# First attention in pieces of 256 queries, two key blocks to a quad, with values and sums in one PSUM bank

## The chip, the cores and the metric

The kernel runs on one core of one Trainium2 chip. The metric is device time of one execution in microseconds, as the median of several runs. TensorE (PE in the profile, its weight loads PEld), VectorE (DVE), ScalarE (ACT), GpSimd (POOL) and the DMA queue of SyncE (SP) work side by side and meet at semaphores.

## What is computed

Two blocks, each wrapped as x = x + layernorm(block(layernorm(x))), on x of 4 sequences of 1024 tokens by 128 features, in fp32.

```python
# block 1: causal attention, 16 heads of 64, keys and values from a latent of 32
q = x @ Wq;  latent = x @ Wkv_down;  k, v = latent @ Wk_up, latent @ Wv_up
y = softmax(mask(q @ k.T / sqrt(64))) @ v @ Wout
# block 2: causal attention with rotary embedding, 16 heads of 8, then top-2 of 8 experts
q, k, v = heads(layernorm(x) @ Wqkv);  q, k = rope(q), rope(k)
x = x + softmax(mask(q @ k.T / sqrt(8))) @ v @ Wproj
moe = experts of 512 hidden units, capacity 1024 tokens each, gates from layernorm(x) @ Wgate
```

## The kernel before

**The work.** Both attentions take their 16 heads in groups of four. A "group" g is four heads of one sequence, so each attention has 16 of them: g = 0 to 15 (g < FIRST2) is the first attention, 16 to 31 the second. In the first one the key and value weights are absorbed into the queries and the output, so a key row is the 32-wide latent (held in three parts in fp32r, 96 rows, plus two rows that subtract the row maximum) and a value row is the same latent for all heads.

For each group the kernel does:

- *queries* (`queries`, L1072): the absorbed queries, split by VectorE into a high and a low part, and copied by DMA into one of three slots of `stack` (`load1`).
- *max* (`max_scores`, L1087 on TensorE, L1462 on VectorE): scores with queries as rows, for the row maxima alone. A tile is two banks of `tile_ps`, and there are two tiles. VectorE adds the causal mask and takes the maximum. The maxima are turned into rows (L1094, L1480) and stored into `stack` by DMA.
- *score* (`score`, L1106; `exponential`, L914): scores again, with keys as rows and up to 512 queries as columns, into one bank of `score_ps`; ScalarE takes the exponential into `probs`. One such matmul with its exponential is a unit.
- *mask* (L699): on a diagonal block GpSimd zeroes the triangle of a 128 by 128 part for four heads at once.
- *values* and *sums* (`values`, L1123; `sums`, L1132): value rows, and a matrix of ones, by the exponentials. The four heads run side by side in four strips of 32 columns of the array. Each fp32 matmul stands in the trace as two instructions, so a step of four heads shows as x8.
- *drain* (L875): ScalarE copies sums to `sum_inv` and values to `attended`; *flip* (L1142, L1484) turns the sums and takes the reciprocal, *widen* (L703, GpSimd) and *spread* (L1150, L1489) multiply `attended` by it.

A **quad** is four heads of one key block. `QUAD_LIST` has 12 of them for a group: the queries come in two chunks of 512 (BANK), chunk 0 with key blocks 0 to 3, chunk 1 with key blocks 0 to 7. On the diagonal a block only takes the queries from `off` on, so the columns are 512, 384, 256 and 128 (score matmuls never under 256). `probs` has PROBS = 3 slots of a quad each: the exponentials of a quad wait until the values and sums of the quad three before are done.

**PSUM.** Of eight banks, four are the two tiles, three are `score_ps` and one is `value_ps`. During the first attention the third bank of `score_ps` is `sum_ps`, so scores have two banks. When the last drain of the first attention is done, it becomes the third score bank. In the second attention the values carry the sum as a ninth column, and there is no sums step.

**The order.** All engines walk one list, `PLAN.steps`, laid out in Python before the kernel is built. `Plan` keeps a clock for each engine and at each point picks, of the steps that can start, the one for which TensorE idles least. A score's bank is the one that comes free first; its reuse is guarded by the exponential of the unit that used it before (`bank_at`). The values of a chunk's first quad wait for the drain before it (`chunk_free`), a drain waits for the flip before it (`may_drain`, and a wait for `tile_done` in `drain`).

`attended` has a slot for each of the four groups of a sequence. After the fourth, the output projection reads all four (`project`, L1160). The plan therefore holds the last values of chunk 0 of the next sequence's first group until the projection is done:

```python
held = g % GROUPS == 0 and 0 < g < FIRST2 and q == CB - 1 and ("project", g // GROUPS - 1, 1) not in self.passed
```

After each sequence a chain of further steps (two norms, `h`, `qkv`, rotation, `qk`) is laid between those of the following groups; `h` and `qkv` use score banks too (L1170, L1179, drained by L933 and L875), so the profile names the ACT lines of `h_t` and `x_rows` as what such a bank waits for.

## Time and profile before

| | |
|---|---|
| median of 3 runs | 1813.81 us (1812.33 to 1817.2) |
| the profiled execution | 1810.96 us |
| its span, first to last instruction | 1809.2 us |
| mean granted TensorE clock | 0.922 of full |
| TensorE matmul / weight load busy | 1561.8 / 900.5 us |
| VectorE / ScalarE / GpSimd busy | 1170.5 / 817.9 / 358.2 us |

The first attention runs from about 110 to 950 us, the second until about 1550, and the experts and the end take the rest. In a timeline row the first number is when the first of the merged instructions starts and the second how long they last together; a matmul's duration has in it the time for its last column to leave the array, so two neighbours overlap, and the distance from one start to the next is what TensorE spends on it.

### The profile page before, as it was taken

How to read it: one execution, taken by the hardware profiler on the slowest of the kernel's cores; microseconds unless marked ns; L12 is line 12 of the kernel's file. 1: busy time of each engine (PE TensorE's matmuls, PEld its weight loads, DVE VectorE, ACT ScalarE, POOL GpSimd, SP SyncE). 2: the span in 40 equal slices, each digit the busy share in tenths (PEclk: the TensorE clock that was granted, in tenths of full speed). 3: DMA queues.
4: the chain of work that ended last, by engine and by line, in shares of the span. 5: the costliest groups of instructions: out<-in, count | busy, mean ns of one | idle time of the engine just before them, and what ended most of it. 6: DMA issues, size and time to landing. Idle time of an engine off the chain costs nothing. (4 is left out here: it accounts for less than half of the span.)

```text
span 1809.2 us, 28224 instructions
## 1 busy us (share of the span) xinstructions
PE 1561.8 (86%) x9809; PEld 900.5 (50%) x9809; DVE 1170.5 (65%) x3512; ACT 817.9 (45%) x1857; POOL 358.2 (20%) x469
## 2 busy tenths in 40 slices
PE   4789999999999999999999998999999999439930
PEld 3444554545454445555455555554555554328820
DVE  3674666758568566776667878787878873413326
ACT  1125455354435445354554654565544637013312
POOL 1001111012111211013220131122114104035532
PEclk9769999999999999999998998899988989569975
DMA  3311111112112021210111124011101000014441
GB/s 82 70 36 33 31 37 34 25 36 82 36 37 48 2 83 36 48 37 33 53 24 31 35 107 166 19 31 31 26 15 49 20 2 13 21 39 125 118 106 47
DMA packets 69416, 86.18 MB, mean 48 GB/s; under 512 B 12955, under 2 KB 54954, under 8 KB 68761
## 3 DMA queue, kind: packets, MB, share of 16 engines
q1 hardware_dynamic: 65176, 79.07, 16.6%
q0 software_dynamic: 4096, 5.30, 0.9%
q8 instruction: 78, 1.28, 0.3%
q14 instruction: 66, 0.53, 0.1%
HBM read 31.72 MB, written 29.43 MB: 34 GB/s over the span
## 5 line engine op out<-in xcount | busy, mean ns | idle before, releaser
L1462 DVE CUSTOM_DVE_ANT_0 tile_ps<-tile_ps,late_key 128x128 f32<-128x128 f32 (+7 forms) x1024 | 757.5, 782 | 307.2 <-PE tile_ps L1087 302.5
L914 ACT ACTIVATE probs<-score_ps 128x512 f32<-128x512 f32 (+3 forms) x1536 | 671.6, 494 | 613.8 <-PE score_ps L1106 602.5
L699 POOL TENSOR_SCALAR_AFFINE_SELECT probs<-probs 128x512 f32<-128x512 f32 x256 | 166.2, 650 | 976.5 <-ACT probs L914 976.2
L1106 PE MATMUL score_ps<-stack,latent 98*128 98x512 f32 (+2 forms) x768 | 268.5, 403 | 23.9 <-ACT probs L914 17.1
L1087 PE MATMUL tile_ps<-stack,q_all 96*128 96x512 f32 (+2 forms) x768 | 241.8, 406 | 19.2 <-DVE max_of L1462 18.0
L1087 PE MATMUL tile_ps<-latent,stack 96*128 96x512 f32 (+2 forms) x768 | 231.4, 394 | 13.9 <-DVE max_of L1462 9.2
L1106 PE MATMUL score_ps<-q_all,stack 104*128 104x512 f32 (+2 forms) x768 | 233.7, 389 | 2.4 <-ACT probs L914 2.1
L1087 PEld LDWEIGHTS tile_ps<-stack,q_all 96*128 96x128 f32 x768 | 134.2, 206 | 138.5 <-DVE max_of L1462 92.3
L1106 PEld LDWEIGHTS score_ps<-stack,latent 98*128 98x128 f32 x768 | 136.6, 189 | 133.4 <-ACT probs L914 68.5
L1087 PEld LDWEIGHTS tile_ps<-latent,stack 96*128 96x128 f32 x768 | 125.5, 198 | 119.6 <-DVE max_of L1462 89.2
L1106 PEld LDWEIGHTS score_ps<-q_all,stack 104*128 104x128 f32 x768 | 138.7, 200 | 78.3 <-ACT probs L914 56.0
L1123 PE MATMUL value_ps<-probs,latent_rows 128*32 128x512 f32 (+3 forms) x1536 | 164.5, 500 | 3.0 <-ACT attended L875 0.8
L1123 PE MATMUL value_ps<-probs,x_rows 128*9 128x512 f32 (+3 forms) x1536 | 161.8, 493 | 2.9 <-POOL probs L699 1.9
L1132 PE MATMUL score_ps<-probs,ones 128*32 128x512 f32 (+3 forms) x1536 | 159.1, 486 | 0.0
L1462 DVE DVE_READ_ACCUMULATOR2_ANT max_of<- 128x1 f32 x1024 | 145.9, 142 | 0.0
L1132 PEld LDWEIGHTS score_ps<-probs,ones 128*32 128x32 f32 x1536 | 49.4, 110 | 76.0 <-issue 70.5
L720 POOL DMA_INDIRECT token_out<-expert_out,out_at x64 | 62.5, 977 | 78.4 <-DVE expert_out L1716 60.5
L668 POOL DMA_INDIRECT slots_in<-late x64 | 62.9, 982 | 66.0 <-issue 66.0
L976 ACT ACTIVATE hidden<-score_ps,b 128x512 f32<-128x512 f32 x64 | 43.5, 687 | 66.2 <-PE score_ps L1280 66.0
L703 POOL COPY wide_inv<-turn_inv 128x512 f32<-128x512 f32 x32 | 20.5, 640 | 261.2 <-DVE turn_inv L1484 261.2
L1290 PE MATMUL tile_ps<-w,hidden 128*128 128x128 f32 x512 | 59.6, 275 | 0.0
L1280 PE MATMUL score_ps<-expert_in_t,w_parts 128*128 128x512 f32 x192 | 54.3, 419 | 6.0 <-DVE expert_in_t L1699 2.7
(164 smaller groups left out, 1214.7 us busy)
## 6 DMA issues: line engine op xcount, KB each, us to landing
stack<-q_high SPq DMA_DIRECT2D x128, 128.0 KB
stack<-q_low SPq DMA_DIRECT2D x64, 128.0 KB
q_all<-q_scratch SPq DMA_DIRECT2D x48, 128.0 KB
stack<-k_scratch SPq DMA_DIRECT2D x192, 32.0 KB
expert_in<-slots_in SPq DMA_DIRECT2D x8, 516.0 KB, 5.7
q_scratch<-products SPq DMA_DIRECT2D x8, 512.0 KB, 3.1
slots_in<-attended SPq DMA_DIRECT2D x2, 2048.0 KB, 10.7
token_out<-attended SPq DMA_DIRECT2D x2, 2048.0 KB, 18.6
```

Of the source, the lines that this page charges most:

```text
L668: pool.indirect_dma_start(out=slots_in, out_offset=bass.IndirectOffsetOnAxis(ap=put_at[:, k, m:m + 1], axis=0), in_=h2_rows[:, m, :], in_o ...
L699: pool.affine_select(out=part, in_=part, compare_op=ALU.is_ge, fill=0.0, base=0, pattern=[[0, GROUP], [1, P]], channel_multiplier=-1).then ...
L720: pool.indirect_dma_start(out=token_out, out_offset=bass.IndirectOffsetOnAxis(ap=out_at[:, e, m:m + 1], axis=0), in_=expert_out[:, e % 2, ...
L914: act.activation(probs[:, GROUP * (quad % PROBS) + h, off:], score_ps[:, s.bank, off:], ACT.Exp, scale=KDIM ** -0.5 if s.g < FIRST2 else H ...
L976: act.activation(hidden[:, c, f, :], score_ps[:, unit % 2, :], ACT.Gelu, bias=b1[:, e, f:f + 1]).then_inc(hid_done, 1)
L1087: last = pe.matmul(tile[:, col:col + wide], queries_of(s.g, h, STACK, slice(P * qb, P * (qb + 1))), keys_of(s.g, h, STACK, slice(k0, k0 + ...
L1106: pe.matmul(bank_at(s)[:, start:], keys_of(s.g, h, ROWS2, slice(P * kb, P * (kb + 1))), queries_of(s.g, h, ROWS2, slice(BANK * c + start, ...
L1123: last = pe.matmul(value_ps[LATENT * h:LATENT * h + (LATENT if s.g < FIRST2 else HD2 + 1), off:], v, probs[:, GROUP * (quad % PROBS) + h, ...
L1132: last = pe.matmul(sum_ps[LATENT * h:LATENT * (h + 1), off:], ones[:, 0:LATENT], probs[:, GROUP * ((QUADS * s.g + s.what) % PROBS) + h, off:],
L1280: mm = pe.matmul(score_ps[:, unit % 2, :], w1_parts[:, e % 2, low_w, P * f:P * (f + 1)], expert_in_t[:, e % 2, low_x, BANK * c:BANK * (c + ...
L1290: last = pe.matmul(tile_ps[:, 1, BANK * c + P * m:BANK * c + P * (m + 1)], hidden[:, c, f, P * m:P * (m + 1)], w2[:, e % 2, f, :], start=f ...
L1462: ins = dve.tensor_tensor_reduce(row, row, late_key[:, SEQ - keys:], 1.0, MASKED, ALU.add, ALU.max, max_of[:, h, qb:qb + 1])
```

## The change

In the first attention, the queries of a group come in four pieces of 256 (HALF) in place of two chunks of 512. A quad is now four heads by **two** key blocks for one piece: `QUADS1` has 1 + 2 + 3 + 4 = 10 of them a group. A score unit is two matmuls of 256 columns, side by side in one bank, and one exponential of 512 columns, on the diagonal too. Values and sums run per key block, so a full quad has 2 + 2 steps of 256 columns, and a diagonal one has 256 and 128. Values go to columns 0 to 255 of `value_ps`, sums to 256 to 511 of the same bank; the start flag of the first values matmul opens the bank for both, and the sums never set it. The diagonal quad of a piece, always its last one, gets two masks. A drain is two copies of 256 columns, four times a group; a flip still takes 512 columns and comes after each second drain. With `sum_ps` gone, `bank()` chooses among three banks from the start.

`attended` gets KEPT = 5 slots, used in turn; the hold is now on the first quad of a group g >= 5 until the projection of sequence (g - 5) // 4 is done. The second attention keeps its quads (`QUADS2`), and all counters of quads, pieces and turns go through `quad_no`, `chunk_no` and `turn_no`. The cost figures of the plan follow (a drain of 570 in place of 1000, 1280 for the two masks, two matmuls of 256 for a unit).

```diff
-QUADS = 12
+HALF = BANK // 2
+PIECES = SEQ // HALF
+KEPT = GROUPS + 1
...
-QUAD_LIST = [(c, kb, off) for c in range(CHUNKS) for kb, off in key_blocks(c)]
+QUADS1 = [(c, p) for c in range(PIECES) for p in range(c + 1)]
+QUADS2 = [(c, kb, off) for c in range(CHUNKS) for kb, off in key_blocks(c)]
...
+def piece_of(g, q):
+
+    if g < FIRST2:
+        c, p = QUADS1[q]
+        return c, p == 0, p == c
+    c, kb, _ = QUADS2[q]
+    return c, kb == 0, kb >= CB * c
...
+def halves_of(q):
+
+    c, p = QUADS1[q]
+    return [(2 * p, 0, 0), (2 * p + 1, P if p == c else 0, HALF)]
...
     def bank(self):
-        return min(range(3 if self.sums_gone else 2), key=lambda k: self.bank_free[k])
+        return min(range(3), key=lambda k: self.bank_free[k])
...
         _, g, c = self.drains[0]
-        return self.flips >= CHUNKS * g + c
+        return self.flips >= turn_no(g, c)
...
-        self.act = max(self.act, ready, self.flipped) + (1000 if first else 500)
+        self.act = max(self.act, ready, self.flipped) + (570 if first else 500)
...
-            held = g % GROUPS == 0 and 0 < g < FIRST2 and q == CB - 1 and ("project", g // GROUPS - 1, 1) not in self.passed
-            if kb == 0:
+            held = KEPT <= g < FIRST2 and q == 0 and ("project", (g - KEPT) // GROUPS, 1) not in self.passed
+            if first:
                 while self.drains and self.may_drain():
                     self.drain()
-                held = bool(self.drains)
+                held = held or bool(self.drains)
...
-        sum_ps = score_ps[:, 2, :]
...
-        attended = sb("attended", [P, GROUPS, SEQ], F32, both)
+        attended = sb("attended", [P, KEPT, SEQ], F32, both)
...
-                        part = probs[:, at:at + GROUP, off:off + P]
-                        pool.affine_select(out=part, in_=part, compare_op=ALU.is_ge, fill=0.0, base=0,
-                                           pattern=[[0, GROUP], [1, P]], channel_multiplier=-1).then_inc(masked, 1)
+                        at = GROUP * (quad_no(s.g, q) % PROBS)
+                        for first in [off + col for _, off, col in halves_of(q)] if s.g < FIRST2 else [QUADS2[q][2]]:
+                            part = probs[:, at:at + GROUP, first:first + P]
+                            pool.affine_select(out=part, in_=part, compare_op=ALU.is_ge, fill=0.0, base=0,
+                                               pattern=[[0, GROUP], [1, P]], channel_multiplier=-1).then_inc(masked, 1)
...
                 if g < FIRST2:
-                    copy(sum_inv[:], sum_ps)
-                    copy(attended[:, g % GROUPS, BANK * c:BANK * (c + 1)], value_ps[:]).then_inc(chunk_free, 1)
+                    copy(sum_inv[:, HALF * (c % 2):HALF * (c % 2 + 1)], value_ps[:, HALF:])
+                    copy(attended[:, g % KEPT, HALF * c:HALF * (c + 1)], value_ps[:, 0:HALF]).then_inc(chunk_free, 1)
...
+                if s.g < FIRST2:
+                    bank, c = bank_at(s), QUADS1[q][0]
+                    for kb, _, col in halves_of(q):
+                        last = pe.matmul(bank[:, col:col + HALF], keys_of(s.g, h, ROWS1, slice(P * kb, P * (kb + 1))),
+                                         queries_of(s.g, h, ROWS1, slice(HALF * c, HALF * (c + 1))), start=True, stop=True)
+                    last.then_inc(scores_ready, 1)
+                    return
...
+                if s.g < FIRST2:
+                    for kb, off, col in halves_of(s.what):
+                        for h in range(GROUP):
+                            pe.matmul(value_ps[LATENT * h:LATENT * (h + 1), off:HALF], latent_rows[:, SB * (s.g // GROUPS) + kb, :],
+                                      probs[:, at + h, col + off:col + HALF], start=kb == 0, stop=True, skip_group_check=True)
+                    return
...
+                for kb, off, col in halves_of(s.what):
+                    for h in range(GROUP):
+                        last = pe.matmul(value_ps[LATENT * h:LATENT * (h + 1), HALF + off:], ones[:, 0:LATENT],
+                                         probs[:, at + h, col + off:col + HALF], start=False, stop=True, skip_group_check=True)
```

## Rows read from the trace of the kernel before

**Rows 1.** The page, busy time of each engine over the span.
```profile
PE 1561.8 (86%) x9809; PEld 900.5 (50%) x9809; DVE 1170.5 (65%) x3512; ACT 817.9 (45%) x1857; POOL 358.2 (20%) x469
```
**Rows 2.** Busy time by window: PE, PEld, DVE, ACT, POOL, granted clock, DMA.
```profile
150.00:850.00 700.00, 664.40 (x4554) 351.60 (x4546) 467.70 (x1292) 343.46 (x796) 107.15 (x158) 1.00 0.17 40
1000.00:1500.00 500.00, 469.62 (x2770) 274.32 (x2763) 397.22 (x1267) 274.82 (x656) 108.09 (x146) 0.92 0.14 45
```
**Rows 3.** Who waited for whom, 150 to 850 us: total us, times, longest.
```profile
PEld tile_ps L1087 <- DVE max_of L1462: 68.2, 125, 1.1
PEld score_ps L1106 <- ACT probs L914: 59.2, 151, 0.9
...
PEld value_ps L1123 <- ACT attended L875: 9.7, 25, 0.8
...
PEld score_ps L1106 <- ACT x_rows L875: 6.2, 9, 0.9
PEld value_ps L1123 <- POOL probs L699: 6.0, 24, 0.3
```
**Rows 4.** The same view, 1000 to 1500 us.
```profile
PEld tile_ps L1087 <- DVE max_of L1462: 74.7, 119, 1.3
PEld score_ps L1106 <- ACT probs L914: 31.7, 75, 0.9
```
**Rows 5.** Groups by line, 150 to 850 us: busy, mean ns | idle before, releasers.
```profile
L1106 PE MATMUL score_ps<-stack,latent 98*128 98x512 f32 (+2 forms) x663 | 231.7, 403 | 21.9 <-ACT probs L914 15.6 <-ACT x_rows L875 3.0 <-ACT h_t L933 1.2
L1087 PE MATMUL tile_ps<-latent,stack 96*128 96x512 f32 (+2 forms) x666 | 188.1, 374 | 4.9 <-DVE max_of L1462 4.1
...
L1106 PEld LDWEIGHTS score_ps<-stack,latent 98*128 98x128 f32 x663 | 117.5, 188 | 116.3 <-ACT probs L914 59.2 <-issue 33.3 <-ACT x_rows L875 6.2
...
L699 POOL TENSOR_SCALAR_AFFINE_SELECT probs<-probs 128x512 f32<-128x512 f32 x112 | 73.9, 660 | 366.1 <-ACT probs L914 366.1
```
**Rows 6.** Groups by line, 1000 to 1500 us.
```profile
L1087 PE MATMUL tile_ps<-stack,q_all 96*128 96x512 f32 (+2 forms) x610 | 194.6, 410 | 15.7 <-DVE max_of L1462 14.7 <-DVEq L1633 0.2
L1106 PE MATMUL score_ps<-q_all,stack 104*128 104x512 f32 (+2 forms) x602 | 182.2, 387 | 1.2 <-ACT probs L914 1.0
```
**Rows 7.** Timeline of TensorE, two score matmuls of 256 and the next start.
```profile
310.75 0.41 PE L1106 MATMUL score_ps<-stack,latent 98*128 98x256 f32 x2
311.00 0.51 PE L1087 MATMUL tile_ps<-latent,stack 96*128 96x512 f32 x2
```
**Rows 8.** Timeline of TensorE, two score matmuls of 512 and the next start.
```profile
179.41 0.62 PE L1106 MATMUL score_ps<-stack,latent 98*128 98x512 f32 x2
179.86 0.51 PE L1087 MATMUL tile_ps<-latent,stack 96*128 96x512 f32 x2
```
**Rows 9.** Timeline of TensorE, values and sums of 512 columns.
```profile
302.94 1.06 PE L1123 MATMUL value_ps<-probs,latent_rows 128*32 128x512 f32 x8
303.82 1.04 PE L1132 MATMUL score_ps<-probs,ones 128*32 128x512 f32 x8
304.79 0.74 PE L1087 MATMUL tile_ps<-latent,stack 96*128 96x512 f32 x2
```
**Rows 10.** Timeline of TensorE, values and sums of 256 columns, with their neighbours.
```profile
312.78 0.51 PE L1087 MATMUL tile_ps<-latent,stack 96*128 96x512 f32 x2
313.21 0.64 PE L1123 MATMUL value_ps<-probs,latent_rows 128*32 128x256 f32 x8
313.67 0.61 PE L1132 MATMUL score_ps<-probs,ones 128*32 128x256 f32 x8
314.22 0.97 PE L1087 MATMUL tile_ps<-latent,stack 96*128 96x512 f32 x4
```
**Rows 11.** Timeline of ScalarE, the first drain after a projection.
```profile
330.86 0.60 ACT L875 ACTIVATE sum_inv<-score_ps 128x512 f32<-128x512 f32 x1 [11.54 <-PE score_ps L1132]
```
**Rows 12.** Timeline of VectorE, the max rows of two groups in a row.
```profile
202.69 0.29 DVE L1480 CAST max_rows<-tile_ps 128x128 fp32r<-128x128 f32 x1 [2.18 <-PE tile_ps L1094]
...
248.30 0.29 DVE L1480 CAST max_rows<-tile_ps 128x128 fp32r<-128x128 f32 x1 [2.18 <-PE tile_ps L1094]
```

124 lines of the change are left out of this document (61 added, 63 removed).

## The prediction

> **What bounds the kernel now.** I read the page first. TensorE is busy for 86% of the span, VectorE for 65% [rows 1]. The busy time by window then says which engine sets the pace in each attention: from 150 to 850 us, the first attention, TensorE shows 664 of 700 us, VectorE 468, ScalarE 343, GpSimd 107, with TensorE's clock granted in full (2.4 GHz); from 1000 to 1500 us, the second, VectorE has risen to 397 of 500 us and the clock is 0.92 [rows 2]. So the first attention is TensorE's, and a change there counts in two ways: columns that TensorE streams, and time in which it waits. A matmul's row holds its way through the array, so "95% busy" hides waits. The waits of TensorE and of its weight loads show them: in 700 us, 59.2 us ahead of score weights for ScalarE to free a score bank (151 times), 68.2 us ahead of the max weights for VectorE to free a tile, 6.2 us for the banks that the qkv copies hold, 9.7 us for the drain ahead of values, 6.0 us for masks [rows 3]. The same view of the second attention, whose plan already has three score banks, gives 31.7 us before scores and 74.7 us before maxima in 500 us [rows 4]. The groups by line give the counts to divide by, and the waits of the matmuls themselves [rows 5, 6].
>
> **What the change does, and what each part costs.** Four parts: the pieces of the first attention are 256 queries wide, a quad is four heads by two key blocks; values and sums share one bank; so the third score bank is there from the start; attended gets a fifth slot.
>
> *Score matmuls.* Before, a head has 12 score matmuls a group: six of 512 columns, two of 384, four of 256. Now it has 10 units of two 256-column matmuls, 20 in all. Two 256-column matmuls one behind the other take 0.25 us to the next start (310.75 to 311.00) [rows 7], two of 512 take 0.45 (179.41 to 179.86) [rows 8]. Per head and group, with 384 taken halfway at 0.175: before 6 x 0.225 + 2 x 0.175 + 4 x 0.122 = 2.19 us, after 20 x 0.122 = 2.44. The difference of 0.25 by 64 heads and groups makes **+16 us** on TensorE, on the path. All of it is the 256 more columns and the fixed part of eight more matmuls.
>
> *Values and sums.* Four heads of 512 columns take 0.88 us (302.94 to 303.82) and, as sums ahead of a full-array matmul, 0.97 [rows 9]; four of 256 take 0.46 and 0.55 [rows 10]. So a piece has a fixed part of 0.04, and leaving the strips costs 0.09. Pieces of 384 and 128, by that line, are 0.67 and 0.25. Per group, before: values 4 x 0.88 + 2 x (0.88 + 0.67 + 0.46 + 0.25) = 8.04; after: six full quads of 2 x 0.46 and four diagonal ones of 0.46 + 0.25 = 8.36. Sums rise by the same 0.32. The switch out of the strips and the one back in (0.43 us for a 512 and a 256 matmul ahead of values, 312.78 to 313.21, where 0.35 would do, so 0.08) [rows 10] come 10 instead of 12 times: -0.34. Net 0.30 by 16 groups: **+5 us**.
>
> *The wait for a score bank.* In the first attention 59.2 + 15.6 us over 663 score matmuls is 0.113 us each [rows 3, 5]; with three banks 31.7 + 1.0 us over 602 is 0.054 [rows 4, 6]. Before 768 x 0.113 = 87 us; after 640 units x 0.054 = 35. **-52 us.** Bounds: no gain, if the next thing waited for is as late; -87 if no such wait is left. I take the rate of the second attention, since it is this loop with three banks.
>
> *Banks of the qkv steps.* 6.2 us, and 3.0 + 1.2 on the matmuls [rows 3, 5], for three of four batches: 14 in all. Half of it goes, as above: **-7 us** (0 to -14).
>
> *Maxima.* The tiles and VectorE's work are untouched, but at a faster pace VectorE is late more often. The wait is (68.2 + 4.1) / 666 = 0.109 us now and (74.7 + 14.7) / 610 = 0.147 in the second attention [rows 3 to 6], where VectorE is at 79% and not 67% [rows 2]. The change brings it to about 69%, a fifth of the way: 768 x 0.038 / 5 = **+6 us** (0 to +29).
>
> *Drains and masks.* The value bank is handed over 64 times and not 32. The wait for it is 9.7 us in the window, 11 over all 16 groups. A drain is two copies of 256 columns and not of 512, so the same wait twice over, somewhat shorter: **+7 us** (0 to +11, or far more, see the rivals). On ScalarE this and the full-width diagonal exponentials add work, which the 357 idle us of its window hide [rows 2]; with that cover gone it would be some 0.7 us a group, 11 in all. Masks: 128 runs of 0.66 us in both [rows 5], but two now stand behind one diagonal quad, so its values are ready 0.66 us later. 24 of 112 masks were waited for [rows 3, 5]; 64 x 24 / 112 x 0.66 = 9, less the half of 7 us that fewer masked quads save: **+5 us** (0 to 42). GpSimd's widen copies stand behind a mask in its queue at times and get later by the same 0.66 us; only a spread waits for them, whose tile comes when the plan has scores and maxima to run, so I take 0 (without that cover 32 x 0.66 = 21).
>
> *The fifth slot.* Today the fourth quad of a batch's first group waits for the last projection; ScalarE sits idle for 11.54 us there [rows 11]. TensorE is busy with the projection meanwhile, so little is gained: 0 (0 to -6 over three batches). The zeroing and its DMAs read four slots as before, 0. SP's queue has the same transfers at the same points, 0.
>
> Sum: 16 + 5 - 52 - 7 + 6 + 7 + 5 = -20 us, against the profiled execution's 1811.0 us: 1791. That run lies 2.8 us under the median of 1813.8, so the median should come at **1794 us**.
>
> **A rule against the trace.** Two 256-column matmuls with different keys as weights and the same rows of the array follow each other in 0.12 us each, although a load's own row is 188 ns, so loads run beside the matmul before [rows 5, 7]. Were they not hidden, 512 more loads of 0.188 us would add 96 us. 
> **The rivals.** (a) *The maxima take over.* What the bank gives, the tiles take: the wait per max matmul goes to the second attention's 0.147, +29 and not +6. For it: VectorE's wait is already the largest. Against it: VectorE has 232 idle us in the window. Time: 1794 + 23 = 1817. A milder form with half of it stands at 1806. Chance 0.2.
> (b) *The value bank turns over too slowly: slower.* At each of 64 piece ends values must wait for mask pair, sums, drain. With three probs slots, scores can run only two quads ahead; if TensorE has no score or max work left, each end costs the mask pair (1.3) and the drain. The forecast turns into a loss when an end costs more than 0.2 + 20 / 64 = 0.5 us; at 0.8 us it is +51 and not +12: 1833. For it: four ends a group and the mask always in the last quad. Against it: a quad's values and sums are 1.8 us of some 4.5, so score and max work is there to fill a gap, and only 25 short waits are seen today. Chance 0.17.
> (c) *More is gained.* Score waits all but vanish and the evenly sized quads let the plan fill gaps: another 25 us, 1769. Chance 0.15.
> (d) *Loads are not hidden,* as above: 1890. Chance 0.01.
> The forecast has the remaining 0.47, with a range of its own of 1780 to 1806.
>
> **The numbers.** About 0.3% (5.4 us) is what a measurement can tell from no change. Faster takes the forecast, (c) and the milder (a): 0.69. No change takes the rest of (a) but its end and a mild (b): 0.13. Slower takes (b), (d) and the end of (a): 0.18. The range runs from 1768, near (c), to 1820, past (a) and short of (b).
>
> **What would show it.** Right: the scores line has 1280 matmuls of 256 columns; values and sums 20 pieces a group; the wait of score weights for ScalarE falls to near half; the time between two groups' max rows falls from 45.6 us (202.69 to 248.30) by one to two [rows 12]; the second attention as before. Wrong: waits for the drain or the mask ahead of values of tens of us (b); the wait ahead of maxima grown by over 20 us (a); two score matmuls of a unit over 0.3 us apart (d); or a second attention that moved by over 5 us, since the plan is laid anew from there too.

## The result and the profile after: 1844.4 us, 1.6% slower

| | before | after |
|---|---|---|
| median, same chip | 1814.32 us (4 runs) | 1844.43 us (4 runs, 1837.92 to 1845.07) |
| ratio, 95% interval | | 1.0157 [1.013, 1.0183] |
| span of the profiled execution | 1809.2 us | 1843.0 us |
| mean granted TensorE clock | 0.922 | 0.889 |
| first attention: first max matmul to last sums | 846.9 us | 843.0 us |
| second attention: last sums to last values | 619.3 us | 654.7 us |
| the rest, to the end | 268.4 us | 269.7 us |

The last three lines are read from the timeline of TensorE: in the changed kernel the first max matmul starts at 75.6 us, the last sums at 918.7, the last values of the second attention at 1573.3. These marks are used for all kernels below, in place of the rough 110, 950 and 1550 us given ahead of the prediction. The part that was rewritten gained 4 us. The second attention, whose code is the same, lost 35. How far a single profile can be trusted is seen from kernels whose first attention has exactly the same steps in the same order: with those of the changed kernel it took 839.9 to 846.1 us (after, e1, e9, e13, e16, e18 below), with those of the kernel before 845.7 to 847.3 (before, e10, e15, e17). So the gain of 4 us holds on average, but between two single profiles a difference of a few us says little.

The page of the changed kernel, busy time of each engine over the span, against [rows 1]:

```profile
PE 1565.0 (85%) x12369; PEld 1029.0 (56%) x12369; DVE 1176.3 (64%) x3512; ACT 823.9 (45%) x1793; POOL 360.5 (20%) x469
```

TensorE has 2560 more matmuls and only 3 us more busy time. Busy time by window of the changed kernel, columns as in [rows 2] (PE, PEld, DVE, ACT, POOL, granted clock, DMA):

```profile
150.00:850.00 700.00, 656.03 (x6701) 456.06 (x6697) 470.30 (x1297) 345.06 (x730) 100.71 (x153) 0.97 0.17 41
1000.00:1500.00 500.00, 453.56 (x2639) 261.85 (x2637) 374.95 (x1170) 264.13 (x632) 102.19 (x138) 0.90 0.14 45
```

In both windows TensorE's busy time fell (from 664.4 and 469.6), and so did the clock (from 1.00 and 0.92). No other engine shows as the new bound; the time is in gaps and in the clock.

Groups by line of the changed kernel, 150 to 850 us, against [rows 5] (L1143 scores, L1166 values, L1180 sums, L737 masks):

```profile
L1143 PE MATMUL score_ps<-stack,latent 98*128 98x256 f32 x1088 | 192.1, 297 | 1.1 <-DMA stack<-max_rows 1.1
L1143 PEld LDWEIGHTS score_ps<-stack,latent 98*128 98x128 f32 x1088 | 162.1, 191 | 31.6 <-issue 10.4 <-ACT probs L952 4.4 <-DMA stack<-max_rows 1.8
L1166 PE MATMUL value_ps<-probs,latent_rows 128*32 128x256 f32 (+1 forms) x2180 | 140.3, 376 | 3.6 <-ACT attended L913 3.4
```

The change does what it says: all score matmuls of the first attention have 256 columns, and the idle time ahead of score weights fell from 116.3 to 31.6 us. The timeline of TensorE in the changed kernel, against [rows 7, 10]:

```profile
312.52 0.65 PE L1143 MATMUL score_ps<-stack,latent 98*128 98x256 f32 x4
313.00 0.52 PE L1123 MATMUL tile_ps<-latent,stack 96*128 96x512 f32 x2
```

Two units, four matmuls with a load each, take 0.48 us to the next start: 0.12 us a matmul, as forecast. A unit's two matmuls have different key blocks, so each of these loads brings other weights than the one before it. Who waited for whom in the changed kernel, 150 to 850 us (total us, times, longest), against [rows 3]:

```profile
ACT sum_inv L913 <- DVE turn_inv L1530: 69.9, 17, 8.5
...
PEld tile_ps L1123 <- DVE q_low L1497: 22.6, 11, 2.4
PEld tile_ps L1123 <- DVE max_of L1508: 21.0, 56, 1.2
PE tile_ps L1123 <- DVE q_low L1497: 19.9, 11, 2.1
...
PEld value_ps L1166 <- ACT attended L913: 9.1, 18, 0.9
...
PE tile_ps L1123 <- DVE max_of L1508: 6.0, 18, 1.0
...
PEld score_ps L1143 <- ACT probs L952: 4.4, 21, 0.5
```

The wait for a score bank went from 59.2 to 4.4 us, far more than I forecast, and the wait of max weights behind VectorE's maxima from 68.2 to 21.0, where I had forecast a rise. In their place stand 22.6 us of max weights behind `q_low` (19.9 us of it seen on the matmuls too; 1.9 before), and ScalarE's drains now wait 69.9 us for the flip (1.7 before). One such place in the changed kernel; first ScalarE, then TensorE, each as start, duration and, in brackets, the idle time ahead:

```profile
226.44 0.38 ACT L913 ACTIVATE sum_inv<-value_ps 128x256 f32<-128x256 f32 x1 [8.30 <-DVE turn_inv L1530]
```

```profile
219.98 3.68 PE L1108 MATMUL tile_ps<-xn_t,absorbed_q 128*128 128x512 f32 x4 [0.36 <-DVE max_of L1508]
223.50 0.60 PE L1189 MATMUL tile_ps<-ident,sum_inv 128*128 128x128 f32 x4
226.24 1.11 PE L1123 MATMUL tile_ps<-latent,stack 96*128 96x512 f32 x4 [2.14 <-DVE q_low L1497]
```

The flip (L1189) stands behind a queries step (L1108). A drain waits for that flip, the values bank for the drain, the `probs` slots for the values; so no score may run. The next maxima are still those of the same group, but of the two tiles one holds the flip and the other the queries, until VectorE has written `q_low` from it. Nothing is left for TensorE but to wait. Its clock falls at such a place; the same kernel, by window, TensorE's busy time first and the granted clock third from the end:

```profile
220.00:224.00 4.00, 4.00 (x8) 1.68 (x8) 1.14 (x3) 0.00 (x0) 0.00 (x0) 0.57 0.00 0
224.00:228.00 4.00, 1.86 (x13) 1.01 (x16) 3.27 (x6) 0.66 (x2) 0.61 (x1) 0.86 0.16 33
228.00:232.00 4.00, 4.00 (x37) 2.29 (x30) 1.56 (x5) 0.44 (x1) 0.00 (x0) 0.71 0.89 198
```

The clock is at half from 220.1 us, ahead of the wait of 2.14 us, and again from 226.9, right behind it. The four queries matmuls take 3.52 us to the next start there. At full clock the same step takes 1.72:

```profile
578.45 1.88 PE L1108 MATMUL tile_ps<-xn_t,absorbed_q 128*128 128x512 f32 x4
580.17 0.60 PE L1189 MATMUL tile_ps<-ident,sum_inv 128*128 128x128 f32 x4
```

From 122 us to the last sums the clock is at its lower level (1.2 GHz) for 0.6 us before and for 51.2 us after, in many short stretches. The longest idle time of TensorE in there is 0.52 us before and 2.14 after. Of the waits of 2.1 us those that end at 175.7, 226.2, 322.4, 375.9 and 687.1 have half clock within 1.2 us, those that end at 275.1, 582.9 and 790.6 have not; some half stretches, as the one from 220.1, stand behind no such wait. The first attention is thus where gains on banks were paid back, in part in waits for a tile, in part in clock. The distance between the max rows of two groups, timeline of VectorE, against [rows 12]:

```profile
198.16 0.29 DVE L1526 CAST max_rows<-tile_ps 128x128 fp32r<-128x128 f32 x1
...
248.73 0.29 DVE L1526 CAST max_rows<-tile_ps 128x128 fp32r<-128x128 f32 x1
```

That is 50.6 us, and 47.3 to the next, where 45.6 was to fall by one or two. Single distances depend on which steps the plan laid between: from the rows of group 2 to those of group 15 the mean is 51.1 us before and 50.3 after. The span of the whole attention is the better measure: 843.0 for 846.9.

**The second attention.** Who waited for whom, 1000 to 1500 us, against [rows 4]:

```profile
PEld tile_ps L1123 <- DVE max_of L1508: 71.4, 111, 1.4
PEld score_ps L1149 <- ACT probs L952: 42.0, 87, 1.7
...
PE score_ps L1149 <- DMA q_all<-max_rows: 13.9, 1, 13.9
```

A new wait of 13.9 us for a DMA, once. And the busy time of both kernels from the last sums to the max rows of group 24, the ninth of the sixteen groups, the kernel before first:

```profile
921.50:1230.40 308.90, 292.57 (x1759) 171.20 (x1751) 247.52 (x793) 175.37 (x422) 63.02 (x87) 0.94 0.19 61
```

```profile
918.70:1264.00 345.30, 308.15 (x1763) 179.07 (x1757) 248.06 (x788) 178.13 (x428) 64.02 (x87) 0.88 0.16 55
```

The same work (1759 and 1763 matmuls; VectorE 248 us in both) takes 36.4 us more. TensorE idles 37.2 us in place of 16.3, and it streams 15.6 us longer at a clock of 0.88 in place of 0.94. From there to the last values both kernels take the same (310.4 and 309.3). So the loss lies within half of the second attention: 21 us of gaps, and 16 us of longer streaming that goes with the lower clock.

### The profile page after: what moved, and what is told of

Same layout as the page of the kernel before. It is cut to its first block and busy times, and to the rows that moved or that the text cites. A ratio compares the mean times of both kernels' runs of the same rounds, so it can differ in the third digit from the quotient of the medians.

```text
span 1843.0 us, 33247 instructions
## 1 busy us (share of the span) xinstructions
PE 1565.0 (85%) x12369; PEld 1029.0 (56%) x12369; DVE 1176.3 (64%) x3512; ACT 823.9 (45%) x1793; POOL 360.5 (20%) x469
## 3 DMA queue, kind: packets, MB, share of 16 engines
q1 hardware_dynamic: 65176, 79.07, 16.3%
## 5 line engine op out<-in xcount | busy, mean ns | idle before, releaser
L952 ACT ACTIVATE probs<-score_ps 128x512 f32<-128x512 f32 (+3 forms) x1408 | 663.3, 543 | 560.4 <-PE score_ps L1143 299.8
L737 POOL TENSOR_SCALAR_AFFINE_SELECT probs<-probs 128x512 f32<-128x512 f32 x256 | 166.8, 664 | 1020.8 <-ACT probs L952 1020.6
L1123 PE MATMUL tile_ps<-stack,q_all 96*128 96x512 f32 (+2 forms) x768 | 249.2, 419 | 26.6 <-DVE max_of L1508 25.7
L1123 PE MATMUL tile_ps<-latent,stack 96*128 96x512 f32 (+2 forms) x768 | 236.7, 402 | 34.8 <-DVE q_low L1497 23.6
L1149 PE MATMUL score_ps<-q_all,stack 104*128 104x512 f32 (+2 forms) x768 | 236.9, 392 | 16.4 <-DMA q_all<-max_rows 13.9
L1143 PE MATMUL score_ps<-stack,latent 98*128 98x256 f32 x1280 | 225.1, 296 | 1.1 <-DMA stack<-max_rows 1.1
L1143 PEld LDWEIGHTS score_ps<-stack,latent 98*128 98x128 f32 x1280 | 189.9, 190 | 36.5 <-issue 12.7
L1166 PE MATMUL value_ps<-probs,latent_rows 128*32 128x256 f32 (+1 forms) x2560 | 165.1, 377 | 4.2 <-ACT attended L913 4.0
L1180 PE MATMUL value_ps<-probs,ones 128*32 128x256 f32 (+1 forms) x2560 | 159.3, 367 | 0.0
L1180 PEld LDWEIGHTS value_ps<-probs,ones 128*32 128x32 f32 x2560 | 84.3, 113 | 48.2 <-issue 6.7
L913 ACT ACTIVATE sum_inv<-value_ps 128x256 f32<-128x256 f32 (+1 forms) x96 | 44.0, 458 | 135.7 <-DVE turn_inv L1530 75.7
L1166 PEld LDWEIGHTS value_ps<-probs,latent_rows 128*32 128x32 f32 x2560 | 68.5, 111 | 62.3 <-ACT attended L913 10.6
## 6 DMA issues: line engine op xcount, KB each, us to landing
token_out<-attended SPq DMA_DIRECT2D x2, 2048.0 KB, 17.6
```

The costliest lines, as they stand in the source:

```text
L737: pool.affine_select(out=part, in_=part, compare_op=ALU.is_ge, fill=0.0, base=0, pattern=[[0, GROUP], [1, P]], channel_multiplier=-1).then ...
L952: act.activation(probs[:, GROUP * (quad % PROBS) + h, off:], score_ps[:, s.bank, off:], ACT.Exp, scale=KDIM ** -0.5 if s.g < FIRST2 else H ...
L1123: last = pe.matmul(tile[:, col:col + wide], queries_of(s.g, h, STACK, slice(P * qb, P * (qb + 1))), keys_of(s.g, h, STACK, slice(k0, k0 + ...
L1143: last = pe.matmul(bank[:, col:col + HALF], keys_of(s.g, h, ROWS1, slice(P * kb, P * (kb + 1))), queries_of(s.g, h, ROWS1, slice(HALF * c, ...
L1149: pe.matmul(bank_at(s)[:, start:], keys_of(s.g, h, ROWS2, slice(P * kb, P * (kb + 1))), queries_of(s.g, h, ROWS2, slice(BANK * c + start, ...
L1166: pe.matmul(value_ps[LATENT * h:LATENT * (h + 1), off:HALF], latent_rows[:, SB * (s.g // GROUPS) + kb, :], probs[:, at + h, col + off:col ...
```

## The experiments

All ratios are to the kernel before, with a 95% interval, five rounds or three; first and second are the two attentions as above, in us, from one profile each.

| run | ratio | first | second |
|---|---|---|---|
| before | | 846.9 | 619.3 |
| after | 1.0157 [1.013, 1.0183] | 843.0 | 654.7 |
| e1_rows_first | 1.0236 [1.0218, 1.0254] | 839.9 | 665.8 |
| e2_two_banks | 1.0131 [1.011, 1.0152] | 869.9 | 621.1 |
| e3_four_slots | 1.0039 [1.0021, 1.0056] | 858.1 | 624.2 |
| e4_two_sum_inv | 1.0179 [1.0158, 1.02] | 845.6 | 654.1 |
| e5_late_two | 1.0183 [1.0147, 1.0218] | 844.6 | 656.1 |
| e6_before_five_slots | 1.0099 [1.0066, 1.0132] | 846.4 | 639.4 |
| e7_before_split_scores | 1.001 [0.9992, 1.0029] | 849.0 | 619.9 |
| e8_no_queries_ahead_of_flip | 1.0063 [1.0044, 1.0083] | 839.6 | 639.5 |
| e9_load_cost | 1.0365 [1.0348, 1.0382] | 845.3 | 693.9 |
| e10_before_load_cost | 1.0294 [1.0277, 1.0311] | 847.3 | 679.2 |
| e11_no_queries_load_cost | 1.0259 [1.0241, 1.0276] | 845.0 | 677.6 |
| e12_no_queries_four_slots | 1.0035 [1.0021, 1.005] | 861.2 | 617.7 |
| e13_after_then_old_order | 1.0015 [0.9997, 1.0033] | 842.3 | 628.7 |
| e14_no_queries_then_old_order | 0.996 [0.9937, 0.9982] | 840.4 | 623.0 |
| e15_before_then_new_order | 1.0154 [1.0121, 1.0188] | 845.7 | 651.9 |
| e16_zeroing_behind_rows | 1.0077 [1.0061, 1.0093] | 846.1 | 638.0 |
| e17_before_zeroing_behind_rows | 0.9996 [0.9984, 1.0009] | 845.9 | 621.6 |
| e18_old_crossover | 1.0072 [1.0054, 1.0091] | 840.1 | 638.8 |

The first group of runs asks what each part of the change is worth in the first attention; the runs also let the plan be laid anew, and what the second attention then does is taken up below.

**e7: split matmuls alone, in the kernel before,** the plan kept.

```diff
-                pe.matmul(bank_at(s)[:, start:], keys_of(s.g, h, ROWS2, slice(P * kb, P * (kb + 1))),
+                if s.g < FIRST2 and start == 0:
+                    for col in (0, BANK // 2):
+                        last = pe.matmul(bank[:, col:col + BANK // 2], keys_of(...), queries_of(..., slice(BANK * c + col, ...)), start=True, stop=True)
```

> The kernel before, with each score matmul of 512 columns in the first attention issued as two of 256, the same plan and columns. It measures the price of the split alone. Theory: 384 more matmuls at 0.02 us each by the pairs of 256 and 512, so +5 to +10 us, partly taken up by TensorE's waits. Rival (the weight load of the second is not hidden): 384 x 0.1 us, +30 us or more.

Ratio 1.001, first attention +2 us. TensorE's timeline in that kernel, two split score units and the next start:

```profile
188.12 0.64 PE L1109 MATMUL score_ps<-stack,latent 98*128 98x256 f32 x4
188.60 0.62 PE L1087 MATMUL tile_ps<-latent,stack 96*128 96x512 f32 x2
```

The four halves take 0.48 us to the next start where the two whole ones took 0.45 [rows 8], though the row of one load is 190 ns. 384 more loads cost 2 us in all, less than the 5 to 10 expected. The two halves here have the same keys as weights; that loads of other keys are hidden as well is shown by the changed kernel's own 0.12 us a matmul. Together they exclude rival (d), and say that of my +16 us the fixed part of a matmul is small.

**e2: two score banks in the changed kernel's first attention.** All else of the change stays.

```diff
-        return min(range(3), key=lambda k: self.bank_free[k])
+        return min(range(3 if self.value >= quad_no(FIRST2) else 2), key=lambda k: self.bank_free[k])
```

> The changed kernel with only two score banks in the first attention; pieces of 256, the shared bank and the fifth slot stay. Theory (the bank gives what I had taken, the split takes it back): waits of score weights for ScalarE come back to 60 to 80 us, and the first attention ends 25 to 45 us later than 919 us. Rival (the bank is worth nothing, as the tiles take over whatever it gives): the first attention ends within 8 us of 919.

First attention 869.9: against before, the pieces, the split, the shared bank and the fifth slot cost 23 us; against after, the third bank gives 27. Who waited for whom in this kernel, 150 to 850 us:

```profile
PEld score_ps L1143 <- ACT probs L952: 42.9, 143, 0.7
...
PE score_ps L1143 <- ACT probs L952: 8.1, 21, 0.5
```

The wait is less than the 60 to 80 us expected. The 8.1 us of the matmuls lie within the 42.9 of their weights: it is one wait, seen twice. So the third bank takes 42.9 - 4.4 = 38.5 us of it away in 700 us, 47 over the 847 of the attention, and gives 27 us of time, a little over half of it.

**e3: four slots of attended in the changed kernel; e6: five in the kernel before.**

```diff
-KEPT = GROUPS + 1
+KEPT = GROUPS
```

> The changed kernel with four slots of attended, so that the first quad of groups 4, 8 and 12 is held for the projection. Theory (the slot is worth nothing in itself, but the plan is laid anew): the first attention ends within 10 us of 919; where the second attention starts in another phase, as its steps do here (the load of group 18 comes behind the scores of group 16, as before the change), its loss goes, and the end is 1815 to 1830. Rival (the slot matters): ScalarE idles over 8 us at three projections and the first attention is 15 to 25 us longer.

> The kernel before with the fifth slot of attended alone. Against the changed kernel the fifth slot was worth 15 us of the first attention. Theory (the slot spares ScalarE's 11.5 us idle at three projections and TensorE can use it): the first attention ends 5 to 20 us before 921. Its plan has the load of group 18 ahead of the scores of group 16, so the second attention should take more than 640. Rival (with two banks the hold costs TensorE nothing): the first attention ends within 4 us of 921.

In the kernel before the fifth slot does nothing for the first attention (846.4). In the changed one it is worth 15 us (858.1 without). The timeline of ScalarE in e3 has the drain after a projection, against [rows 11]:

```profile
329.13 0.38 ACT L913 ACTIVATE sum_inv<-value_ps 128x256 f32<-128x256 f32 x1 [16.98 <-PE value_ps L1180]
```

It waits 17.0, 16.7 and 17.6 us at the three places of this kind, where 11.5 was the wait before: now the first quad of a group is held and not the fourth, and values and sums stand in one bank. That this is why four slots hurt more is argued, not tried. I had put the slot at 0 from the kernel before, which was right there and wrong here.

**e4: two buffers of sum_inv,** so that a drain needn't wait for the flip ahead of it; the plan's rule and the waits follow, in the second attention too, and no flip is laid while a spread is due.

```diff
-        return self.flips >= turn_no(g, c)
+        return self.flips >= turn_no(g, c) - (g < FIRST2)
...
-        sum_inv = sb("sum_inv", [P, BANK], F32, both)
+        sum_inv = sb("sum_inv", [P, 2, BANK], F32, both)
```

> The changed kernel with two buffers of sum_inv, so that a drain of the first attention waits for the flip before the last one (and a flip is only laid when no spread is due). Theory (flip chain): the drain of a group's first piece, which waits up to 8.5 us for the flip of the group before, blocks exponentials behind it on ScalarE, TensorE runs dry and its clock is halved for 3.4 us at a time; without it ScalarE's wait for turn_inv (70 us in 150 to 850) falls under 15, the clock of the first attention is full nearly throughout, and it ends at 890 to 905 instead of 919. Rival (the added columns and the tiles set the time): it ends at 914 to 922.

The drains' wait for the flip falls from 69.9 to 18.6 us, and nothing is gained (845.6 for 843.0). It goes to the drains' wait for sums, 34.5 to 68.1 us. The theory that taking this wait away brings the gain fell; since other waits grew and TensorE's clock is at half for 75.1 us in place of 51.2, what the wait itself costs is not shown.

**e8: no queries step while a drain or a flip is due.**

```diff
+            if kind == "queries" and (self.drains or any(other[1] == "flip" for other in self.special)):
+                continue
```

> The changed kernel, whose plan lays no queries step while a drain or a flip is due. Theory (the drain of a group's first piece waits on ScalarE for the flip, and the flip stands behind the queries step's two VectorE passes and slow matmuls): ScalarE's wait for turn_inv falls from 70 us to under 25 in the first attention, TensorE's clock is halved for less than 25 us of it instead of 51, and it ends at 895 to 912. The plan also has the scores of group 16 ahead of the load of group 18, so the second attention takes 618 to 630: 1785 to 1812 us. Rival (the maxima set the pace whatever the flip does, as with two sum_inv buffers): the first attention ends at 914 or later.

TensorE no longer waits for `q_low` (no such line in 150 to 850 us), the drains' wait for the flip is 41.0 us, and the first attention takes 839.6 us, 3.4 less, which is within what profiles of one order differ by. The max weights' wait for VectorE is up from 21.0 to 32.1 us. On the matmuls themselves, the waits for a tile that VectorE holds are 36.9 us in 700 after and 32.4 here (10.2 before): they change their name more than their size. The clock is still at half for 54.6 us, where under 25 was expected, so the wait for `q_low` was not its cause alone. That it ends at 910.8, inside the 895 to 912 expected, comes mostly from its start, 4 us earlier. The second attention takes 639.5 us, not the 618 to 630 expected.

**e12: e8 with four slots.**

> No queries step while a drain or flip is due, and four slots of attended. The plan's steps from group 18 on come in the order of the kernel before. If what the second attention takes is set by that order alone, it takes 618 to 626 us here; the hold costs the first attention 10 to 15 us over the 839.6 of the same with five slots: 1812 to 1825 in all. If the order is not what matters, the second attention stays near 639.

First attention 861.2, 21.6 us over e8 where 10 to 15 were expected: the loss by four slots again. The second attention takes 617.7, as the theory of the order has it.

By now the second attention had taken 617.7 to 624.2 us in some kernels and 639 to 666 in others, with the same code. I compared the lists of steps, identical ones counted from the end against the kernel before: 1779 steps in e2, e3 and e12 and all in e7, that is all from group 16's first quads on; 715 in after and e1, 425 in e5, 71 in e4, 6 and 8. All that kept the old order take 617.7 to 624.2 us, all that did not take more.

**e1: rows ahead of a load in SyncE's queue.** My first theory of the second attention: rows wait behind a load of 15 transfers.

```diff
+            at = [k for k in range(len(queue) - 1) if queue[k].kind == "load" and queue[k + 1].kind == "rows" ...]
+            for k in at:
+                queue[k], queue[k + 1] = queue[k + 1], queue[k]
```

> Theory (order): the first attention ends at 919 us as in the changed kernel, and what was lost lies in the second, where the plan now puts the 15 transfers of a group's load ahead of the max rows of groups 16 and 20 in SyncE's queue (10 and 11 us late). With the rows ahead, the scores of group 16 start near 928 instead of 938 and those of group 20 near 1105 instead of 1117, the second attention gets 15 to 25 us shorter: 1820 to 1830 us. Rival (the loss of the second attention is something else, such as the lower clock or the fifth slot): the rows go out on time and the end stays within 5 us of 1844.

Slower, 665.8 us. TensorE then waits 13.9 us, in two waits of up to 8.7, for `stack<-k_scratch`, the keys of the load that was put second, and still 8.8 us for rows. Moving rows ahead of the load only moved the lateness.

**e5: two banks for group 15 alone,** to let the second attention start in another phase.

```diff
-        return min(range(3), key=lambda k: self.bank_free[k])
+        return min(range(2 if quad_no(15) <= self.score // GROUP < quad_no(16) else 3), key=lambda k: self.bank_free[k])
```

> The changed kernel, but group 15 alone has two score banks again, so that the maxima of group 16 keep up. Theory (phase: whoever enters the second attention with the maxima of group 16 done goes through it in 620 us, as the kernel before and the runs with two banks and with four slots did; whoever has to wait for them there takes 654 to 666): scores of group 16 start within 3 us of the end of the first attention, that end stays at 915 to 928 and the second attention takes 618 to 628: 1808 to 1820 us. Rival (the third bank or the fifth slot slows the second attention by itself): it takes 650 or more again.

The scores of group 16 now start at the end of the first attention, not 20 us behind it, and the second still takes 656.1, with a wait of 10.9 us for max rows in it. The phase theory fell.

**e9, e10, e11: the plan's cost of a load** raised, in after, in before and in e8.

```diff
-        self.sp = max(self.sp, at) + LOADS2 * 430
+        self.sp = max(self.sp, at) + LOADS2 * 1250
```

> The changed kernel, whose plan counts 1250 ns for each transfer of a second-attention load on SyncE, as the trace shows them, and not 430. Nothing else differs. Theory (the second attention is lost where TensorE, which keeps its order, meets a transfer that the plan believed landed: 13.9 us for the max rows of group 20): with the true figure TensorE waits under 4 us for transfers after 920 us and the second attention takes 620 to 635 us instead of 655; the first is as in the changed kernel up to group 13: 1808 to 1825 us in all. Rival (the plan of the second attention is a matter of luck, or the load chain itself is the bound): 645 us or more.

> The same figure of 1250 ns in the kernel before, as a control. Theory: its own order hardly ever waits for a transfer (0.4 us), so it gains little or nothing: second attention 612 to 625 us, 1805 to 1818 in all. Rival (the order of the kernel before is the lucky one, and another laid with a truer figure loses as the changed kernel did): 635 us or more.

> Both: no queries step while a drain or flip is due, and 1250 ns for a load's transfer. First attention 835 to 845 us from the first max (839.6 in the run with the first edit alone, 846.9 in the kernel before), second 615 to 632 by the theory of the transfers: 1790 to 1812 us, at or below the kernel before. Rival: second at 639 or more, 1820 or more.

The 1250 ns came from the load behind the zeroing transfers (below), whose transfers take three to four times as long to issue as others. The waits for transfers go (1.9 us is left in e11), and the second attention takes 678 to 694 us, in the kernel before too. With the load planned as slow, the plan lays maxima in lumps: the max weights' wait for VectorE is 139.5 us over the second attention of e10, 86.4 in the kernel before. The theory fell; what it showed is that the order alone can cost 60 us with no wait for a transfer (e10 against before).

**e13, e14, e15: the order itself.** Each kernel keeps its own steps up to the last sums of the first attention; the steps after them stand in the order of another kernel's plan: after with before's, e8 with before's, before with after's. In e13 1026 steps stand elsewhere than before the splice, in e15 1022; none is added or left out. The score banks of the moved steps are dealt anew, the one used longest ago first.

```diff
+PLAN.steps = renumbered(PLAN.steps[:1805] + [s for a, b in TAIL for s in PLAN.steps[a:b]])
```

> The changed kernel to its last sums of group 15, step for step; all steps behind that in the order that the kernel before has them. Theory (order of steps): the second attention takes 618 to 632 us in place of 655, as scores and maxima of group 16 to 25 come in the old interleaving; the first stays at 843: 1808 to 1822 us. Rival (something that the first attention leaves behind: late maxima of group 16, the clock, the fifth slot): the second takes 645 or more.

> The same behind the first attention without queries ahead of a flip (839.6 us). Theory: second attention 617 to 626: 1797 to 1808 us, 0.3 to 0.9% under the kernel before. Rival: as in that run, second 639, 1822 or more.

> The converse: the kernel before to its last sums of group 15, then the changed kernel's order. Theory: the first attention stays at 847 us and the second takes 640 to 660, though nothing in this kernel but the order of its steps has changed: 1832 to 1852 us. Rival: 620 to 628, 1812 to 1820.

All three as this theory expects, 1816.34, 1804.25 and 1843.59 us. The new first attention with the old order of the rest has the time of before (1.0015); the kernel before with the new order of the rest has the time of after (1.0154). So the loss is in the order of the steps behind the first attention, and in nothing that the diff writes there. It also says what the change is worth without the new order: nothing that can be told from zero. e14 is 0.4% faster than the kernel before, its interval clear of 1, the best of all.

**e16, e17: the zeroing transfers.** Among the steps of group 19 the plan lays four zeroing steps, and behind the last of them SyncE writes zeros over two DRAM buffers in five transfers of up to 2 MB. SyncE's queue in the changed kernel (start, duration of the issue, transfers):

```profile
1088.92 2.21 SPq L844 DMA_DIRECT2D token_out<-attended  x2
1091.17 1.27 SPq L846 DMA_DIRECT2D slots_in<-attended  x1
1092.53 1.19 SPq L806 DMA_DIRECT2D q_all<-q_scratch  x1
1093.76 5.03 SPq L810 DMA_DIRECT2D stack<-k_scratch  x4
...
1108.98 1.31 SPq L821 DMA_DIRECT2D q_all<-max_rows  x2
```

and the wait at the end of it, timeline of TensorE:

```profile
1116.54 1.65 PE L1149 MATMUL score_ps<-q_all,stack 104*128 104x512 f32 x3 [13.91 <-DMA q_all<-max_rows]
```

The load of group 22 stands right behind the five and takes SyncE 16.4 us to issue; VectorE wrote the rows of group 20 at 1097.8, and they leave at 1109.0, behind it. In the kernel before the queue is:

```profile
1076.25 1.31 SPq L783 DMA_DIRECT2D q_all<-max_rows  x2
1078.89 0.80 SPq L806 DMA_DIRECT2D slots_in<-attended  x2
...
1084.60 5.01 SPq L772 DMA_DIRECT2D stack<-k_scratch  x4
```

The load is as slow there, but the rows left ahead of it, and nobody waits. e16 moves the five transfers behind the rows of group 20 in the changed kernel, e17 behind those of group 21 in the kernel before:

```diff
+                    if s.g == 20:
+                        zero_slots()
...
-                elif s.kind == "zero" and s.what == GROUPS - 1:
-                    zero_slots()
```

> The changed kernel; only the five zeroing transfers (slots_in<-attended, token_out<-attended, up to 2048 KB each) move in SyncE's queue, from ahead of the load of group 22 to behind the rows of group 20. Theory one: in the new order these transfers stand ahead of that load and so of the rows of group 20; the load's transfers take 5.03 us for four k_scratch ones and 1.2 us for each q_scratch one against about 0.35 each elsewhere, the rows are issued 11 us late, TensorE waits 13.9 us, and its clock is then granted at half for 30.7 us from 1090.5 on. Then the 13.9 us wait falls under 3 us, the half-clock stretch there shortens to some 10 to 15 us, and the second attention falls from 654.7 by 14 to 24 us: median 1820 to 1831. Theory two: the queue only shows a lateness that the order brings anyway, as with the rows moved ahead of loads: the wait turns up in another place and the median stays within 1838 to 1850.

> The kernel before, with the same five transfers moved behind the rows of group 21. Control: there the rows of group 20 are issued ahead of them, and no wait of TensorE for a transfer is over 0.4 us, so both theories expect 1808 to 1818. A time above 1822 would say that the transfers hurt wherever they stand (the loads of groups 24 and 25 would then be the late ones).

SyncE's queue in e16:

```profile
1090.92 0.32 SPq L806 DMA_DIRECT2D q_all<-q_scratch  x1
1091.29 1.33 SPq L810 DMA_DIRECT2D stack<-k_scratch  x4
...
1101.08 1.31 SPq L821 DMA_DIRECT2D q_all<-max_rows  x2
1102.43 0.92 SPq L844 DMA_DIRECT2D slots_in<-attended  x2
```

The load takes 5.2 us, the rows leave in time, the wait is gone, and the second attention falls by 16.7 us, 1827.23 us in all (1.0077). The half clock around it falls from 30.7 to 17.1 us, where theory one had 10 to 15. The control stays at 0.9996. So these five transfers, ahead of a load whose successor in the queue was awaited, are half of the loss. The two orders differ little here: before, the rows of group 20 stand three steps ahead of the last zeroing step, in the new order 13 steps behind it. e1 could not show that, since it left them where they were.

**e18: the crossover.** In the new order 21 max steps of group 17 stand between one score and the next, the last 15 of them in a row (the expectation's 19 is miscounted). TensorE in e16, whose order this also is (the first and two later rows of the stretch):

```profile
923.72 1.20 PE L1123 MATMUL tile_ps<-stack,q_all 96*128 96x512 f32 x4 [1.18 <-DVE max_of L1508]
...
933.96 2.04 PE L1123 MATMUL tile_ps<-stack,q_all 96*128 96x512 f32 x4 [0.35 <-DVE max_of L1508]
...
938.75 2.38 PE L1123 MATMUL tile_ps<-stack,q_all 96*128 96x512 f32 x4 [0.24 <-DVE max_of L1508]
940.93 1.06 PE L1149 MATMUL score_ps<-q_all,stack 104*128 104x512 f32 x2
```

For 17 us TensorE goes at VectorE's pace, and its clock is granted at half for 20.5 us. It looked like the rest of the loss. e18 is e16 with the steps up to the rows of group 18 in the old order, as in e13, and all behind them in the new one.

> The kernel of the run before (zeroing transfers behind the rows of group 20); in addition the steps from the last sums of the first attention to the rows of group 18 stand in the old order (190 steps), all after them in the new one. In the new order 19 max steps of group 17 follow each other with no score between them, from 923.7 to 940.9 us: TensorE runs at VectorE's pace, ScalarE idles, and the clock is granted at half for 20.5 us; the rows of group 18 come 94.7 us after the last sums, in the old order 73.8 to 82.6. Theory one: this crossover is most of what is left of the loss, so 10 to 18 us go: median 1809 to 1817. Theory two: the unevenness stays in the order for many groups (scores laid between the rows of 18 to 22: 29, 67, 36, 60 in the new order, 58, 39, 57, 47 in the old) and costs there; then under 6 us go: 1821 to 1829. In between, both.

1825.71 us, second attention 638.8: nothing gained, as theory two has it. The lonely maxima are gone and group 18's rows come 82.5 us behind the last sums in place of 93.2, but group 20's come 180.1 and 179.2 us behind them, group 24's 331.1 and 330.4. In e13, with the old order all the way, these are 164.2 and 318.5. Up to the rows of group 20 the new order also has 46 more matmuls, so the fair stretch is from the rows of group 18 to those of group 24, with the same matmuls in both; e13 first, then e18:

```profile
1001.90:1237.80 235.90, 224.41 (x1338) 129.27 (x1334) 190.29 (x612) 136.50 (x333) 49.61 (x69) 0.93 0.20 69
```

```profile
997.50:1246.10 248.60, 231.12 (x1338) 132.89 (x1338) 191.63 (x612) 137.86 (x336) 50.45 (x69) 0.90 0.19 66
```

The third part is these 12.7 us (behind them e18 is 2.5 faster): 6.0 of gaps and 6.7 of longer streaming at a lower clock. Scores laid between the rows of groups 18 to 22, one to the next: 29, 67, 36, 60 in the new order (39, 67, 36, 60 in e18), 58, 39, 57, 47 in the old. My reading is that with few scores beside a group's maxima TensorE waits for VectorE, and with many VectorE waits. The first half of it shows in the traces: over the second attention TensorE's matmuls wait 29.4 us behind maxima in e13 and 35.3 in e18. The rest is argued.

The 35.4 us of the second attention are then: 16.7 for the zeroing transfers (after to e16), 9.3 for the order otherwise (e16 to e13), and 9.4 that stay with the old order (e13 to before), where the first attention ends with fewer of group 16's steps done; group 17's rows come 50.6 us after the last sums in e13, 41.9 before. All three are differences between single profiles. The ratios, over several runs each, split the whole loss of 1.57% into 0.80, 0.62 and 0.15, the last not told from zero. The transfers are only one way to lose: e6 and e8, whose orders are others again and whose longest wait of TensorE for a transfer is 3.0 us, take 639.4 and 639.5 us. That it is the mix and not some one pair of steps in it was not tried.

## Why the prediction was wrong

I forecast -20 us and it became +33.8 in the profiled execution. Two steps failed, and either would have done: with the old order behind it (e13) the change is still no gain (1.0015).

**"The second attention as before."** The sum has no term for it. That the plan is laid anew from there stood among the things that would make the prediction wrong, unpriced, and it was the whole sign: +35.4 us. "SP's queue has the same transfers at the same points, 0" is the same error in one line: the transfers are the same, their neighbours are not, and one group's rows behind a load that stands behind the zeroing transfers cost 16.7 us (e16). The list of steps could have been laid and compared ahead of any time. None of the rivals had this mechanism, and the result lies beyond the range.

**"The wait for a score bank, -52."** The mechanism was right and the wait fell even below the forecast, to 0.008 us a unit and not 0.054 (4.4 us over 544 units). The price was wrong, in two ways. The 59.2 and 15.6 us that I added are one wait: 15.5 of the 15.6 us on the matmuls fall inside the idle time ahead of their weights. And I counted a microsecond of wait ahead of weights as a microsecond of time, but weight loads run ahead of matmuls, and most of that wait stood beside streaming: TensorE's own idle time in the window was 35.6 us (700 less 664.4), less than the 59.2 + 68.2 of the two waits. e2 against after shows -27 for the bank, half of my -52. The forecast for the other parts, pieces, values, drains and masks together, was +33 (16 + 5 + 7 + 5), and e2 shows +23, the half clock (37.8 us) and the new wait for `q_low` (19.5 us on its matmuls) in it.

*Score matmuls, +16.* Right in pitch (0.12 us), and the loads are hidden: +2 us for 384 split matmuls in e7, and 0.12 us a matmul in the changed kernel, whose loads alternate between two key blocks. I had read [rows 7] as two matmuls with different keys; the heads of one key block share the same latent rows as weights, so that row could not show it.
*Maxima, +6.* The wait of max weights behind maxima fell from 68.2 to 21.0 us, so rival (a) as I worded it is out for the first attention. But most of the 68.2 had stood beside streaming. The wait that held up max matmuls themselves rose from 4.1 us [rows 5] to 25.9, 6.0 behind maxima and 19.9 behind `q_low`, which had no term. So the tiles did take back time, by the hold of the queries on a tile; e8 removes the wait for `q_low`, but leaves 32.4 of the 36.9 us that matmuls wait for tiles, and moves the first attention by 3.4 us, within the scatter.

*Drains, +7, and masks, +5.* The wait of values for the drain is 9.1 us in the window (9.7 before), for the mask under 0.2. Rival (b), that the value bank turns over too slowly, had the right sign, not the right place: the waits are ScalarE's for the flip, 69.9 us, and e4, which took 51.3 of them away, gained nothing.

*The fifth slot, 0.* 0 in the kernel before (e6), 15 us in the changed one (e3). What a slack is worth in one order of steps need not be what it is worth in another.

*qkv banks, -7.* Not told apart from the third bank by any run.

What stays open: how much of the first attention's missing gain, 16 us of the 20, is the clock. It is granted at half for 51.2 us. The six profiles with the same order of steps say that it may be most of it: with 37.5 us at half clock (e1, e18) the first attention takes 839.9 and 840.1 us, with 45.2 (e13) 842.3, with 51.2 (after) 843.0, with 54.6 (e9) 845.3, with 58.0 (e16) 846.1. That is 0.3 us for each us at half clock, and carried on down to none it makes about 15 us for the 51.2, an estimate far outside what was measured. Against so simple a rule stands e4 with another order, 75.1 us and 845.6. No run kept the clock of the changed first attention full.

## What to carry to other kernels

Where one planner lays the whole program, a local change re-lays everything after it: lay both lists of steps and compare them first, and where they differ, give the rest of the program a term and a range of its own (here -2 to +75 us for the same instructions). A wait ahead of a weight load is no time by itself: look at the idle time of the matmuls, and do not add the two, as they are one wait seen twice. And keep bulk transfers that nobody awaits soon out from in front of small ones that somebody does.

## What the hardware showed

- Behind five transfers of up to 2 MB, SyncE took 16.4 us to issue a load of 15 transfers (up to 1.3 us each), against 5.2 us (0.31 to 0.36 each) for the same load in e16.
- Four score matmuls of 256 columns, each with a load of a row of 190 ns and other weights than the one before, take 0.12 us each; 384 matmuls of 512 split in two cost 2 us in all.
- The clock was at half for 51.2 us in the first attention of the changed kernel, whose longest idle time of TensorE was 2.14 us, and for 0.6 before, with 0.52 us at most. Five of eight waits of 2.1 us had half clock within 1.2 us, three had not.
- The second attention of the kernel before took 619.3 us, and 651.9 (e15) and 679.2 (e10) with nothing changed but the order of its steps; over all kernels 617.7 to 693.9.
